# Moving the gate's second pass and the down weight out of the pass between two GEMMs

## The diff under test

The second sigmoid, product and rounding of the gate run in the up stage, two units of 1024 beside each up unit: first-pass units 0 to 47 beside up units 0 to 23, second-pass units beside up units 24 to 47, through a ring of five buffers. The split and transposed x of the gate stage is stored in device memory, a block at a time, and the up stage loads it. The down weight is prepared beside the gate GEMM as a third kind of item (16 tiles of which 12 differ), stored, and loaded in the last 12 groups of the pass. The pass keeps the quantising of up, the product and its maximum, with four up buffers in place of two. The index order of the split down weight in the on-chip buffer changes with it.

```diff
+BLOCK_ITEMS = ((("w", 0),), (("x", 0), ("d", 0)), (("x", 1),), (("x", 2), ("d", 1)), (("x", 3),), (("w", 1),))
 # gate stage, SyncE, after the store of a unit
+        if item.kind == "d":
+            sp.wait_ge(turns.low, item.n + 1 + OFF)
+            sp.dma_start(dram["down_hl"][bass.ds(item.two, 1), down_g(item)].rearrange("o p i -> (o p) i"),
+                         down_part[:, item.j, :, :, :].bitcast(F32).rearrange("p a c i -> p (a c i)")).then_inc(down_stored[item.j], 16)
+        elif item.kind == "x" and item.j == 3:
+            sp.wait_ge(turns.low, item.n + 1 + OFF)
+            sp.dma_start(dram["x_hl_mid"][(2 * item.two + item.par + 1) % N_BLK],
+                         x_hl[:, 1 - item.par, :, :, :].bitcast(F32).rearrange("p a c i -> p (a c i)")).then_inc(x_stored[item.par], 16)
...
 # up stage: RING = 5
+    def jobs_at(u):
+        return [m for m in (2 * u, 2 * u + 1) if 0 <= m < 2 * N_UNITS]
+    def wait_slot(eng, m):
+        if RING <= m < N_UNITS + RING:
+            eng.wait_ge(g2_max, m - RING + 1)
+        elif m >= N_UNITS + RING:
+            eng.wait_ge(g2_quantised, m - N_UNITS - RING + 1)
 # SyncE
+        def load_gate(m):
+            if m < N_UNITS:
+                wait_slot(sp, m)
+                sp.dma_start(work[:, m % RING, :], dram["gate"][m]).then_inc(gate_in[m % RING], 16)
+        for u in range(N_UNITS):
...
+            for m in jobs_at(u):
+                load_gate(m + RING - 1)
+            sp.wait_ge(acc_out, u + 1 + OFF)
+            sp.dma_start(dram["up"][u], out[:, u % 2, :, :].rearrange("p a i -> p (a i)")).then_inc(stored[u % 2], 16)
 # ScalarE
+        for u in range(N_UNITS):
+            act.wait_ge(acc_ready, u + 1 + OFF)
+            act.wait_ge(stored[u % 2], 16 * (u // 2) + 16)
...
+            for half in (0, 1):
+                last = nc.scalar.activation(out[:, u % 2, half, :], acc[u % 3][half][:, :], ACT.Copy)
+            last.then_inc(acc_out, 1)
...
+            for m in jobs_at(u):
+                if m < N_UNITS:
+                    act.wait_ge(gate_in[m % RING], 16 * (m // RING) + 16)
+                    nc.scalar.activation(gq(m), work[:, m % RING, :], ACT.Copy, scale=sc["gate_c"][:, 0:1]).then_inc(gate_quantised, 1)
+            for m in jobs_at(u):
...
+                nc.scalar.activation(work[:, m % RING, :], gq(m), ACT.Sigmoid, scale=sc["gate_scale"][:, 0:1]).then_inc(sigmoid_done, 1)
+                requantise(m - N_UNITS - 3)
 # VectorE
+        for u in range(N_UNITS):
+            up_size(u)
+            jobs = jobs_at(u - 1)
+            for m in jobs:
+                product(m)
+            for m in jobs:
+                if m < N_UNITS:
+                    size(m)
...
 # the pass between the GEMMs: UPS = 4; w_items are the 12 down tiles
+        for n in range(N_GRP):
+            if n + UPS - 1 < N_GRP:
+                load_up(n + UPS - 1)
+            sp.wait_ge(up_quantised, n + 1)
+            sp.dma_start(dram["up_q"][n], up_q[:, n % 3, :]).then_inc(stored[n % 3], 16)
+            if n >= W_FROM:
+                k = n - W_FROM
+                r, g = w_items[k]
+                if k >= 2:
+                    sp.wait_ge(w_in[k % 2], 16 * (k // 2))
+                sp.dma_start(w_hl[:, 2 * C * P * k:2 * C * P * (k + 1)].bitcast(F32), dram["down_hl"][r, g]).then_inc(w_in[k % 2], 16)
...
+            nc.vector.tensor_tensor(up_f[:, n % UPS, :], g_all[:, 2048 * n:2048 * n + 2048], up_q[:, n % 3, :],
+                                    ALU.mult).then_inc(o_done, 1)
+            if n:
+                size(n - 1)
...
 # down GEMM
-                                                w_hl[:, b_, 4 * g + i, :], start=(g == 0 and i == 0 and (a, b_) == (0, 0)),
+                                                w_hl[:, :, g, b_, i, :], start=(g == 0 and i == 0 and (a, b_) == (0, 0)),
```

More of the change, by code:

```diff
@@ new lines, with blocks_of, two_blocks, gate_product @@
+N_UNITS = N_BLK * PAIRS
+BLOCK_ITEMS = ((("w", 0),), (("x", 0), ("d", 0)), (("x", 1),), (("x", 2), ("d", 1)), (("x", 3),), (("w", 1),))
+PER_BLOCK = sum(len(items) for items in BLOCK_ITEMS)
+def blocks_of(eng, step):
+    def two_blocks(two):
+        for par in (0, 1):
+            for s in range(PAIRS):
+                step(two, par, s)
+    two_blocks(0)
+    with eng.Fori(1, N_BLK // 2) as two:
+        two_blocks(two)
+def gate_product(nc, sb, sem, held, dram, banks, ident, sc, tops, cols, gate_hl, up_hl, x_hl):
+    turns = Turns(nc, sb, sem, held, "g", [banks[6], banks[7]], ident)
+    acc = [(banks[2 * k], banks[2 * k + 1]) for k in range(3)]
+    out = sb("gate_out", [P, 2, 2, 512], F32)
+    down_part = sb("down_part", [P, 2, 2, C, P], F32R)
+    acc_ready, acc_out, acc_max = sem("gate_acc_ready"), sem("gate_acc_out"), sem("gate_acc_max")
+    stored = [sem("gate_stored0"), sem("gate_stored1")]
+    x_stored = [sem("x_hl_stored0"), sem("x_hl_stored1")]
+    down_stored = [sem("down_stored0"), sem("down_stored1")]
+    x_top, top = sem("x_top"), sem("x_top_all")
+    scales = Scales(nc, sem, "x_scales")
+    n_first = IT
+    WEIGHTS = [k for items in BLOCK_ITEMS for k, _ in items if k != "x"]
+    class Item:
+        def __init__(self, two, par, s, k):
+            idx = sum(len(items) for items in BLOCK_ITEMS[:s]) + k
+            before = n_first + 4 + PER_BLOCK * par + idx
+            self.n, self.half_n = two * (2 * PER_BLOCK) + before, two * PER_BLOCK + before // 2
+            self.slot, self.par, self.two = before % 2, par, two
+            self.kind, self.j = BLOCK_ITEMS[s][k]
+            weights = [w for items in BLOCK_ITEMS for w, _ in items if w != "x"]
+            seen = sum(1 for items in BLOCK_ITEMS[:s] for w, _ in items if w != "x")
+            seen += sum(1 for w, _ in BLOCK_ITEMS[s][:k] if w != "x")
+            self.n4 = 4 * n_first + two * (8 * len(weights)) + 4 * (par * len(weights) + seen)
+    def items_at(two, par, s):
+        return [Item(two, par, s, k) for k in range(len(BLOCK_ITEMS[s]))]
+    def items_before(two, par, s):
+        if s:
+            return items_at(two, par, s - 1)
+        if par:
+            return items_at(two, 0, PAIRS - 1)
+        return [] if isinstance(two, int) and two == 0 else items_at(two - 1, 1, PAIRS - 1)
+    def up_tile(item):
+        return (4 * item.two + (2 * item.par + item.j)) % IT
+    def down_g(item):
+        return min(2 * item.par + item.j, GROUPS - 1)
+    def item_dst(item, part):
+        if item.kind == "w":
+            return up_hl[:, part, :, bass.ds(up_tile(item) * P, P)]
+        if item.kind == "d":
+            return down_part[:, item.j, part, :, :]
+        return x_hl[:, 1 - item.par, part, :, P * item.j:P * item.j + P]
+    def x_dst(part, j):
+        return x_hl[:, 0, part, :, P * j:P * j + P]
+    def first_dst(part, i):
+        return gate_hl[:, part, :, bass.ds(i * P, P)]
@@ L1082, in load_item @@
         turns.load(sp, item.n, item.slot, source)
[L1084 to L1097, removed]
@@ L1102, in sp_program @@
     def sp_program(sp):
[L1103 to L1106, removed]
+        with sp.Fori(0, 3) as r:
+            for k in range(4):
+                turns.load(sp, 4 * r + k, k % 2, dram["L1_ffn_w_gate"][bass.ds((4 * r + k) * P, P), :])
         for n, half_n, k, j in first_x():
@@ L1110, in sp_program, with step @@
             sp.sem_inc(s, 16)
[L1112 to L1124, removed]
-        for s in stored:
-            sp.wait_ge(s, 16 * (N_BLK * PAIRS // 2 + 1))
+        def step(two, par, s):
+            if s == 0:
+                for item in items_at(two, par, 0):
+                    load_item(sp, item)
+            if s + 1 < PAIRS:
+                for item in items_at(two, par, s + 1):
+                    load_item(sp, item)
+            sp.wait_ge(acc_out, 12 * two + (6 * par + s + 1 + OFF))
+            sp.dma_start(dram["gate"][12 * two + (6 * par + s)],
+                         out[:, s % 2, :, :].rearrange("p a i -> p (a i)")).then_inc(stored[s % 2], 16)
+            for item in items_before(two, par, s):
+                store_done(sp, item)
+        blocks_of(sp, step)
+        for s in stored:
+            sp.wait_ge(s, 16 * (N_UNITS // 2 + 1))
+        for s in x_stored:
+            sp.wait_ge(s, 16 * (N_BLK // 2))
+        for s in down_stored:
+            sp.wait_ge(s, 16 * N_BLK)
     def pe_program(pe):
@@ L1130, in pe_program, with step @@
         pe.sem_inc(acc_ready, OFF)
[L1131 to L1134, removed]
+        with pe.Fori(0, 3) as r:
+            for k in range(4):
+                turns.transpose(pe, 4 * r + k, k % 2)
         for n, _, k, j in first_x():
             turns.transpose(pe, n, k)
-        def step(two, par, s, at):
-            u, items = at(0), items_of(two, par)
+        def step(two, par, s):
+            u = 12 * two + (6 * par + s)
             if s == 0:
-                x_done = n_first + 4 + per_block * (2 * two + par) - (1 if next_w else 0)
-                if isinstance(two, int) and two == 0 and par == 0:
```

(174 more changed lines are left out.)

362 lines of the change are left out of this document (114 added, 248 removed).

## The program it belongs to

```python
def act_qdq(x):                      # ACT_BITS = 16
    qmax = 2.0 ** (ACT_BITS - 1) - 1.0
    scale = jnp.maximum(jnp.max(jnp.abs(x)) / qmax, 1e-12)
    return jnp.clip(jnp.round(x / scale), -qmax - 1.0, qmax) * scale
def fixed_qdq_u16(x):
    scale = 1.0 / 65536.0
    return jnp.clip(jnp.round(x / scale), 0.0, 65535.0) * scale
...                                  # lpbq_dequant: 4-bit weights, a scale for every 32
x = act_qdq(x)                                    # 4096 x 512
up = act_qdq(x @ lpbq_dequant(w_up).T)            # 4096 x 1536
gate = act_qdq(x @ lpbq_dequant(w_gate).T)
sig = fixed_qdq_u16(jax.nn.sigmoid(gate))
gate = act_qdq(gate * sig)
o = act_qdq(gate * up)
return o @ lpbq_dequant(w_down).T                 # 4096 x 512
```

## The kernel as it stood

| | before |
|---|---|
| time, median of 3 runs (range) | 2932.42 us (2929.72 to 2933.07) |
| span of the profiled execution (slowest core, the only one) | 2935.2 us |
| TensorE, VectorE, ScalarE, GpSimd busy over the span | 2342.8, 2042.2, 1756.9, 783.0 us |
| matmuls of the gate GEMM, of the up GEMM: busy | 289.6, 279.1 us (1152 each) |
| TensorE busy from 2060 to 2360 us (up GEMM) | 278.9 us of 300, granted clock 0.93 to 1.00 |
| TensorE busy from 2380 to 2600 us (pass) | 11.1 us of 220, granted clock 0.50 |
| VectorE, ScalarE busy from 2380 to 2600 us | 162.3, 117.4 us |
| DMA, mean over the span | 78 GB/s, 230.04 MB moved |

### Profiler output for the unedited kernel

One profiled execution on the slowest core, in us unless ns is written; L12 is line 12 of the kernel. 1 busy time (PEld: TensorE's weight loads), 2 busy tenths in 40 slices (PEclk: granted clock), 3 DMA queues, 4 the chain that ended last, 5 costly groups with the idle time before them and its releaser, 6 DMA issues. The chain is left out here.

```text
span 2935.2 us, 72118 instructions
## 1 busy us (share of the span) xinstructions
PE 2342.8 (80%) x25456; PEld 1920.7 (65%) x25456; DVE 2042.2 (70%) x3830; ACT 1756.9 (60%) x3323; POOL 783.0 (27%) x1082
## 2 busy tenths in 40 slices
PE   4799898998998989989999369998799930006999
PEld 2578777777787777877778257776577720005887
DVE  1688888888888898888888544443466658785543
ACT  0587887888887788888788222222355545653332
POOL 0442333333333334333333211111122223330000
PEclk8799999999999999999999679999899965557999
DMA  3100101001001010010100123333455535553333
GB/s 94 41 17 27 45 17 57 17 20 46 24 26 40 20 53 17 27 45 17 52 20 20 51 85 121 118 111 114 138 195 198 200 122 161 165 178 121 107 102 105
DMA packets 83892, 230.04 MB, mean 78 GB/s; under 512 B 8944, under 2 KB 9072, under 8 KB 83568
## 3 DMA queue, kind: packets, MB, share of 16 engines
q1 hardware_dynamic: 79824, 212.18, 21.4%
q10 hardware_dynamic: 3744, 13.63, 1.4%
HBM read 137.70 MB, written 88.08 MB: 77 GB/s over the span
## 5 line engine op out<-in xcount | busy, mean ns | idle before, releaser
L596 ACT ACTIVATE p<-bank,nmax 128x512 f32<-128x512 f32 x768 | 528.4, 688 | 159.0 <-DVE nmax L631 149.3
L637 DVE TENSOR_TENSOR pT_lo<-bank,pT_hi 128x512 f16<-128x512 f32 x768 | 525.7, 684 | 87.6 <-ACT pT_hi L602 82.7
L493 PE MATMUL bank<-ident,p 128*128 128x128 f32 x3072 | 480.3, 279 | 93.2 <-DVE pT_lo L637 87.9
L631 DVE CUSTOM_DVE_ANT_0 bank<-bank,nbias 128x512 f32<-128x512 f32 x768 | 527.0, 686 | 34.9 <-PE bank L485 19.0
L493 PEld LDWEIGHTS bank<-ident,p 128*128 128x128 f32 x3072 | 365.2, 143 | 240.5 <-issue 117.4
L602 ACT ACTIVATE pT_hi<-bank 128x512 f16<-128x512 f32 x768 | 456.6, 595 | 93.1 <-PE bank L493 93.0
L508 PE MATMUL bank<-v,pT_hi 128*128 128x32 bf16 (+1 forms) x9216 | 487.8, 182 | 1.5 <-DVE pT_lo L637 1.0
L508 PEld LDWEIGHTS bank<-v,pT_hi 128*128 128x128 f16 x9216 | 473.6, 97 | 17.3 <-issue 1.8
L508 PE MATMUL bank<-v,pT_lo 128*128 128x32 bf16 (+1 forms) x6144 | 464.7, 182 | 0.0
L508 PEld LDWEIGHTS bank<-v,pT_lo 128*128 128x128 f16 x6144 | 378.1, 97 | 0.0
L1152 PE MATMUL bank<-gate_stage_x_hl,gate_hl 128*128 128x512 f32 x1152 | 289.6, 408 | 1.8 <-ACT gate_stage_x_hl L976 1.5
(11 more groups left out here) (163 smaller groups left out, 3853.0 us busy)
## 6 DMA issues: line engine op xcount, KB each, us to landing
gate<-gate_stage_out SPq DMA_DIRECT2D x48, 512.0 KB, 2.9
up_stage_work<-gate SPq DMA_DIRECT2D x48, 512.0 KB, 3.2
up<-up_stage_out SPq DMA_DIRECT2D x48, 512.0 KB, 2.9
up_f<-up SPq DMA_DIRECT2D x24, 1024.0 KB, 5.7
kv<-in_ctx SPq DMA_DIRECT2D x35, 512.0 KB, 3.3
c_up_q<-up_q ACTq DMA_DIRECT2D x26, 512.0 KB, 3.4
up_q<-b_up_q SPq DMA_DIRECT2D x24, 512.0 KB, 6.4
x<-in_x SPq DMA_DIRECT2D x9, 1024.0 KB, 6.1
```

What stands on the lines that cost most here:

```text
L493: last = nc.tensor.transpose(pT_bank[u % 2][:, P * c:P * c + P], p[:, u % 3, P * c:P * c + P], ident[:, :])
L596: nc.scalar.activation(p[:, u % 3, :], s_bank[u % 3][:, :], ACT.Exp, bias=nmax[:, u % 4:u % 4 + 1], scale=-1.0, accum_out=rsum[layer][:, t ...
L631: nc.vector.tensor_tensor_reduce(out, out, nbias[:, place.par, layer, :], 1.0, BIG, ALU.add, ALU.min, nmax[:, u % 4:u % 4 + 1]).then_inc(m ...
L637: nc.vector.tensor_tensor(pT_lo[:, u % 2, :], pT_bank[u % 2][:, :], pT_hi[:, u % 3, :], ALU.subtract).then_inc(lo_done, 1)
```

## A guess before measuring

Before, two GEMM stages were taken as bound by TensorE, with a 293 us pass leaving it nearly idle; 2932 - 130 (pass) + 55 (up stage) + 30 (gate stage) = 2887 us, 8 times in 10 between 2845 and 2930 us.

## On the chip

Run time went up by 0.55%.

The changed kernel took 2946.67 us (median of 4 runs, 2945.59 to 2951.05) against 2931.07 us before: a ratio of 1.0055, 95% interval 1.0041 to 1.0069. It is slower by half a per cent.

The account below looks back on a forecast made before the run.

Parts of the forecast that it names:

- The pass, 130 us less: Between up and down GEMM: the pass shrinks from 293 us to an estimated 160 us, a gain of about 130 us.
- The counted 110 us of VectorE: In the pass: only the up product and its maximum stay on VectorE, 24 x 2 x 2.29 us = 110 us.
- the last twelve groups: End of the pass: transfers of about 2 MB a group should hold each of these groups to about 6 us.
- The up stage, 55 us more: Up GEMM: each unit carries two second-pass units, so about 325 us becomes 380 us, a loss of about 55 us.
- a circle in the first half of the stage: Up stage, SyncE queue: store, eviction, maxima and products form a loop of 9.9 us for about 22 units, against 5.8 us of matmuls.
- the second half: Up stage: the other 26 units are bound by ScalarE, 1.19 + 4 x 1.15 us, about 6.0 us each.
- the head: Start of the up stage: 5 us, counted in the 380 us.
- The gate stage, 30 us more: Gate GEMM: 16 more weight tiles cost transposes and waits, longer at tiles beside an x tile; about 30 us more.
- The slower case that was named: Lower TensorE clock: up unit 11.6 us, pass 190 us, gate stage loses 50 us, about 2970 us; slower at all: 0.12.

## Looking back

### Why the prediction was wrong

Forecast were 2887 us, between 2845 and 2930, as 2932 - 130 + 55 + 30; measured were 2946.67 us. The main cause of the outcome: the pass between the GEMMs gained 127 us, but two places in the program order of SyncE's queue cost more. In the up stage the store of a finished unit stood behind a gate load that waits for a maximum; with only these two issues exchanged the kernel took 2857.37 us, 89.3 us less. In the gate stage a small weight load stood behind the 2 MB store of x; with only that load moved ahead the kernel took 2901.21 us, 45.5 us less. With both exchanged and an unused buffer that puts a GEMM operand back in its place, it took 2796.03 us, 0.9545 of the kernel before. So the move of the work was sound, and the order of the transfers lost it.

- **The pass, 130 us less: right.** From the last up to the first down matmul it went from 293.3 to 166.0 us, 127.3 us less. The counted 110 us of VectorE were 109.5 us, and the last twelve groups, put at about 6 us each, took 5.4 us. In five variants of the kernel with the same pass it took 170.5 to 176.9 us, so the gain is 116 to 127 us.
- **The up stage, 55 us more: the right mechanism, mis-sized.** The forecast had a circle in the first half of the stage: the store of a finished unit is issued behind a gate load, the gate load waits for a maximum, the maximum comes after an eviction, and the eviction waits for an earlier store to land. The circle is there. A turn of it was put at 9.9 us and measured 11.3 us. The term at fault is the store, put at 2.9 us. That was its landing time in the kernel before, where the last gate load goes out 1.1 us or more ahead of it. After the change 512 KB gate loads go out 0.4 us ahead of it and right behind it on the same queue, and it lands in 5.0 us; in the second half of the same stage, without gate loads, it lands in 2.6 us. The rest of the turn was some 0.7 us shorter than put. Over 21 turns the 1.4 us between 9.9 and 11.3 are about 30 us. Two smaller errors cancelled: the second half was some 13 us shorter than forecast (131.4 us from the twenty-fourth eviction to the last matmul, against 24 x 6.0), and the head some 13 us longer (39.6 us from the last gate matmul to the third eviction, for which the sum leaves 26.9). From the last gate to the last up matmul the time grew from 331.8 us, which the forecast took as about 325, to 408.7 us, by 77 us.
- **The gate stage, 30 us more: the wrong cause, and too small.** Blamed were the transposes of 16 more weight tiles and longer waits at tiles beside an x tile. The stage grew by 52 us, mostly through seven waits for the one weight tile at each block boundary, whose load now follows the 2 MB store of x: 18.1 us before, 54.2 us after. The 18.1 us, which the forecast read as a cost of all 45 tiles, already stood at these seven boundaries. With that load ahead of the store the GEMM took 320.4 us against 321.4 us before the change, with all the added tiles still in it: their transposes, some 8 us, were made up by shorter waits (14.7 us) and what these saved behind them. The transfers of the stage were not costed in the forecast at all.
- **The down GEMM, not forecast: 8 us more.** Its matmuls stream at 234 in place of 226 ns each. The changed index order of the weight is not the reason (put back alone, the stage stayed at 271.8 us); an unused buffer of 1440 bytes in each partition, which moves the start of the operand that TensorE loads as weights, took it back to 263.6 us.
- **The slower case that was named** (the lower TensorE clock sets the pace of the up stage, the pass stretches to 190 us, the gate stage loses 50 us): the gate's loss was of that size and a unit of 11.3 us is close to its 11.6, but for other reasons. The pass did not stretch (166.0 us), and the clock set no pace: in a turn of 11.2 us TensorE's 24 matmuls took 8.29 us, and then it waited. With the store issued ahead of the gate loads a unit took 7.2 us and the granted clock was 0.94 instead of 0.82.

On queues the Trainium skill, "DMA: Bandwidth & Descriptors", section "Queues, rings and completion order", states that each DMA engine consumes the descriptors of a queue in ring order and that a transfer's semaphore increment lands only after every earlier write of that engine. The traces agree: a 256 KB load issued 0.6 us behind the 2 MB store kept VectorE waiting 8.08 us, and the median landing time of an up-weight load went from 5.6 to 3.7 us when that load was moved ahead.

What stays open: the two exchanges and the shift together gained 150.6 us against 143 us for the parts; the pass alone varies by some 10 us. Why the head of the up stage is longer was not tested. Which of the operand's start addresses are good was not tried beyond the two, nor was the operand moved without the other buffers of its stage.

### What to carry to other kernels

When work is moved beside another stage, draw the circle through the issuing queue as well as through the engines: an issue that waits for a late result holds up every issue behind it, and a store that frees an eviction buffer belongs ahead of prefetches. Take a transfer's time from a place where the same transfers stand beside it. And check the stages that the change doesn't touch: a few bytes of new buffers cost a GEMM 3%.

### What the runs showed of the hardware

**A start address that slows a matmul.** Moved by 608 bytes, the operand that the down GEMM loads as weights took the matmul from 226 to 234 ns; moved by 608 + 1440 = 2048 bytes it was at 226 ns again. In the gate GEMM the operand that TensorE streams, `gate_hl`, moved by the same 608 bytes, and there, away from the waits, a unit of 24 matmuls takes 5.82 to 5.85 us before and 5.84 to 5.85 us after; the operand that it loads there, `x_hl`, was declared at the other end of the on-chip buffer (`side="right"`) and tests nothing here. So the effect was seen in one GEMM, at two start addresses, and why is not settled.

**VectorE and GpSimd take turns.** The gate product on VectorE (two inputs in the on-chip buffer) takes 1.21 us alone. In the second half of the up stage, where it meets GpSimd's rounding of another unit, its median is 2058 ns. Timeline of the changed kernel, 2420 to 2427 us:

```profile
2419.82 1.21 DVE L1404 SCALAR_TENSOR_TENSOR g_work<-g_work,gate_q 128x1024 f32<-128x1024 int32 x1
...
2419.85 2.10 POOL L1383 TENSOR_SCALAR g_work<-g_work 128x1024 int32<-128x1024 f32 x1 [1.02 <-ACT g_work L1370]
...
2423.17 1.06 POOL L1383 TENSOR_SCALAR g_work<-g_work 128x1024 int32<-128x1024 f32 x1 [1.22 <-ACT g_work L1370]
2423.22 3.21 DVE L1404 SCALAR_TENSOR_TENSOR g_work<-g_work,gate_q 128x1024 f32<-128x1024 int32 x2
```

Whichever begins first takes its usual time (1.21 and 1.06 us) and the other about the sum: 2.10 us for GpSimd, and 2.0 of the 3.21 us for the first of two products. The Trainium skill, "SBUF — State Buffer", section "SBUF: two separate sides", calls the port pair that the two share an exclusive lock held for the whole instruction; the trace agrees. It cost no time here: TensorE was busy for all 100 us from 2400 to 2500 us.

**After a wait TensorE is slow for a while.** Stretches of the gate stage after the change (length; busy us of PE, PEld, DVE, ACT, POOL, each with its count; granted clock; DMA share; GB/s): a unit before the long wait, the wait, the unit after it.

```profile
1855.50:1861.30 5.80, 5.80 (x27) 4.42 (x25) 1.22 (x1) 1.16 (x3) 0.00 (x0) 1.00 0.76 316
1861.50:1869.10 7.60, 0.00 (x0) 0.00 (x0) 3.36 (x7) 1.08 (x2) 1.05 (x1) 0.66 0.52 172
1869.90:1877.50 7.60, 7.60 (x26) 6.04 (x25) 3.06 (x7) 0.60 (x1) 1.67 (x2) 0.72 0.41 138
```

The granted clock was 1.00 (2.4 GHz) before 7.81 us of idle time and 0.72 on the mean in the unit after it, which puts part of that unit at the lower level, 1.2 GHz. That unit took 7.77 in place of 5.84 us, and the units behind all seven waits 7.53 to 8.00 us, so each wait cost the gate stage some 2 us more than its own length.
